# A pixart block with the router and the gated outputs token-major, gates spread as rows, and a new order of steps

**Trace summary.** How to read it: one execution, slowest core, us unless ns; L and a number is a source line. 1 busy time by engine, 2 the same in 40 slices (tenths; PEclk the granted TensorE clock), 3 DMA queues, 4 the chain that set the end, 5 groups by cost and what they waited for, 6 DMA issues and landing times.

```text
span 214.7 us, 4199 instructions
## 1 busy us (share of the span) xinstructions
PE 187.4 (87%) x1499; PEld 130.1 (61%) x1499; DVE 144.9 (67%) x376; ACT 134.8 (63%) x290; POOL 109.1 (51%) x118
## 2 busy tenths in 40 slices
PE   7599999999999599359988898889978898799994
PEld 7366745894464279146766575566736566575672
DVE  6757750466262488946888997788986887955442
ACT  4175579412587253437898777789677787579741
POOL 1477329013030045424699882688853887976010
PEclk9999999999999999859999999999999999969999
DMA  5990000000002710400444411264030543100011
GB/s 186 390 374 19 5 0 0 5 0 0 0 0 49 171 27 0 101 3 0 98 99 99 99 39 40 60 144 111 21 87 0 128 110 67 45 3 0 5 49 49
DMA packets 7413, 14.39 MB, mean 67 GB/s; under 512 B 1504, under 2 KB 2016, under 8 KB 7392
## 3 DMA queue, kind: packets, MB, share of 16 engines
q1 hardware_dynamic: 7392, 14.12, 24.5%
HBM read 5.20 MB, written 0.52 MB: 27 GB/s over the span
## 4 chain that ended last, share of the span: by engine, by line
PE 53%; DVE 19%; ACT 9%; DMA 8%; issue 5%; SPq 5%; POOL 1%; DVEq 0%; ACTq 0%
DMA diag<-slots 6%; PE banks L421 5%; PE banks L502 4%; PE banks L503 4%; SPq L1308 4%; PE banks L665 3%; PE banks L738 3%; PE banks L682 3%; PE banks L747 3%; PE banks L685 3%; PE banks L634 3%; DMA res<-in_x_dram 3%; PE banks L573 2%; DVE guard L985 2%; PE banks L626 2%
## 5 line engine op out<-in xcount | busy, mean ns | idle before, releaser
L1260 POOL TENSOR_TENSOR arena<-arena 128x512 f16<-128x512 f32 x64 | 73.2, 1164 | 33.9 <-ACT arena L1169 33.9
L1166 ACT ACTIVATE arena<-banks 128x512 f32<-128x512 f32 x64 | 39.2, 613 | 16.7 <-PE banks L685 16.4
L985 DVE TENSOR_REDUCE guard<-banks 128x4 f32<-128x512 f32 x64 | 40.6, 683 | 11.8 <-PE banks L665 11.4
L1169 ACT ACTIVATE arena<-banks 128x512 f16<-128x512 f32 x64 | 39.5, 617 | 0.0
L682 PE MATMUL banks<-diag,slots 128*128 128x512 f32 x64 | 31.2, 488 | 2.4 <-DVE guard_t L995 2.1
L665 PE MATMUL banks<-diag,slots 128*128 128x512 f32 x64 | 24.3, 446 | 6.1 <-DMA diag<-slots 4.6
L685 PE MATMUL banks<-guard_t,head_sel 128*128 128x128 bf16 x256 | 26.3, 227 | 0.0
L685 PEld LDWEIGHTS banks<-guard_t,head_sel 128*128 128x128 bf16 x256 | 15.0, 100 | 14.4 <-issue 12.0
L1104 ACT ACTIVATE arena<-banks,abias 128x128 f32<-128x128 f32 x56 | 15.8, 384 | 9.5 <-PE banks L503 7.9
L1252 POOL CAST vals<-vrest 128x512 bf16<-128x512 f32 x4 | 2.8, 707 | 31.5 <-DVE vrest L975 31.5
L665 PEld LDWEIGHTS banks<-diag,slots 128*128 128x128 f32 x64 | 11.3, 192 | 9.2 <-DMA diag<-slots 5.6
(11 more groups left out here) (158 smaller groups left out, 376.4 us busy)
## 6 DMA issues: line engine op xcount, KB each, us to landing
diag<-slots SPq DMA_DIRECT2D x48, 128.0 KB, 2.4
diag<-slots SPq DMA_DIRECT2D x32, 64.0 KB, 2.0
hidden_sb<-in_hidden_w_dram SPq DMA_DIRECT2D x1, 768.0 KB, 8.8
layer_sb<-in_layer_dram SPq DMA_DIRECT2D x1, 768.0 KB, 10.5
late_sb<-in_late_dram SPq DMA_DIRECT2D x1, 640.0 KB, 11.0
hidden_sb<-in_hidden_w_dram SPq DMA_DIRECT2D x1, 580.5 KB, 6.6
res<-in_x_dram SPq DMA_DIRECT2D x2, 256.0 KB, 4.2
arena<-in_ctx_turned_dram SPq DMA_DIRECT2D x1, 512.0 KB, 5.4
```

Of the source, the lines that this page charges most:

```text
L985: dve.tensor_reduce(guard[:, i % 2, c * HC:(c + 1) * HC], by_batch(bank(("scores", i, c))), AX_X, ALU.max, negate=True).then_inc(S["scores ...
L1166: act.activation(pf[:, n % PR, :], bank(("probs1", i, c)), ACT.Exp, scale=SCALE1)
L1169: act.activation(ph[:, i % 2, c, :], bank(("probs1", i, c)), ACT.Exp, scale=SCALE1)\
L1260: pool.tensor_tensor(pl[:, i % 2, c, :], pf[:, n % PR, :], ph[:, i % 2, c, :], ALU.subtract)\
```

**Timings so far.**

| what | value |
|---|---|
| time, median of 3 runs | 217.64 us (216.14 to 219.57) |
| the profiled execution: its time, its span | 216.46 us, 214.7 us |
| TensorE (PE) busy | 187.4 us (87%) |
| VectorE (DVE) busy | 144.9 us (67%) |
| ScalarE (ACT) busy | 134.8 us (63%) |
| GpSimd (POOL) busy | 109.1 us (51%) |
| mean granted TensorE clock | 0.976 |
| chain that ended last | PE 53%, DVE 19%, ACT 9%, DMA 8%, issue 5% |

**Computes.**

```python
# layer 0
nx = layer_norm(x, ln_gamma, ln_beta)
weights = softmax((nx @ Wq) @ (ctx @ Wk).T * H**-0.5)
combined = concat([nx, weights @ (ctx @ Wv), anchor])            # anchor = cond, by batch
router_probs = softmax(combined @ router_W + router_b)           # 3 experts
h = silu(einsum('btc,ecr->bter', combined, e_w1) + e_b1)
routed = sum((h @ e_w2 + e_b2) * router_probs[..., None])
g = sigmoid(silu(combined @ gate_w1 + gate_b1) @ gate_w2 + gate_b2)
x = x + g * (routed @ out_w + out_b)
# layer 1
shift_a, scale_a, gate_a, shift_m, scale_m, gate_m = split(silu(c) @ W_mod + b_mod)
q, k, v = split(modulate(ln(x), shift_a, scale_a) @ W_qkv + b_qkv)
x = x + gate_a[:, None] * (attention(q, k, v) @ W_proj + b_proj)
x = x + attention(ln(x) @ W_qc + b_qc, kv of ln(ctx)) @ W_cproj + b_cproj
h = gelu(modulate(ln(x), shift_m, scale_m) @ W_mlp1 + b_mlp1)
x = x + gate_m[:, None] * (h @ W_mlp2 + b_mlp2)
```

**Patch.** The router's logits are made token-major at once: for each batch the activations are the stationary operand and the three router columns the moving one, so the wide matmuls with three output rows, VectorE's bias addition on three partitions and the transposes of logits go; the anchor's and the router's bias come as rows from the `anchor` step, for all 128 tokens. The outputs of self attention's projection and of the MLP are made token-major, with the bias as a row that a matmul spreads; the gates are turned into rows over all tokens by transposes of broadcast columns (`gate_rows`, four times four), copied by ScalarE into the place of the first-layer weights, and VectorE multiplies the bank by them in place and then adds it to the residual. The steps `router`, `attn_y` and `last` go, `late_rows` and `gate_rows` come, `split` is cut in two. The whole list of steps has a new order. The diff, without the parts of the lists and of the bookkeeping that say nothing else:

```diff
+    ("stats", 0), ("v0_out", 0), ("warm", 6), ("kq_w",), ("kq_w_out",), ("norm", 0), ("stats", 1), ("hat_out", 0),
+    ("kq_out", 0), ("s0_out", 0), ("warm", 4), ("kq_out", 1), ("p0_t_out", 0), ("kq", 0), ("v0", 0), ("norm", 1),
+    ("hat", 0), ("kq", 1), ("v0", 1), ("s0", 0), ("p0", 0), ("hat_out", 1), ("stats", 2), ("begin", 0, 0),
+    ("anchor",), ("p0_t", 0), ("w2_t_out", 0), ("hat", 1), ("begin", 0, 1), ("ev_out", 0), ("stats", 3),
+    ("v0_out", 1), ("anchor_out",), ("s0_out", 1), ("norm", 2), ("ev", 0), ("hidden_out", 0, 0), ("split", 0),
+    ("hidden_out", 0, 1), ("probs_out", 0), ("s0", 1), ("p0", 1), ("w2_t", 0), ("w2_t_out", 1), ("row_cols_out",),
+    ("router_p", 0), ("begin", 0, 2), ("hidden", 0, 0), ("rows_out",), ("row_cols",), ("begin", 0, 3), ("w2_t", 1),
+    ("hidden_out", 0, 2), ("norm", 3), ("hat_out", 2), ("hidden_out", 0, 3), ("gate1_out", 0), ("hidden", 0, 1),
+    ("w2_out_out", 0), ("probs", 0), ("hidden_out", 0, 4), ("hidden", 0, 2), ("w2_out_out", 1), ("expert_out", 0),
+    ("gate1", 0), ("rows",), ("hat", 2), ("hidden", 0, 3), ("p0_t_out", 1), ("hidden_out", 0, 5), ("hat_out", 3),
+    ("gate2_out", 0), ("hidden", 0, 4), ("p0_t", 1), ("w2_out", 0), ("hidden_out", 1, 0), ("w2_out", 1),
+    ("hidden", 0, 5), ("ev", 1), ("late_rows",), ("late_rows_out",), ("split", 1), ("gate2", 0), ("expert_out", 1), ("expert", 0), ("hat", 3),
+    ("expert", 1), ("ev_out", 1), ("expert", 2), ("expert", 3), ("hidden_out", 1, 1), ("expert_out", 2),
+    ("probs", 1), ("hidden", 1, 0), ("hidden", 1, 1), ("hidden", 1, 2), ("mod",), ("expert_out", 3), ("hat", 4),
+    ("values", 0), ("hidden_out", 1, 2), ("gate1", 1), ("proj", 0), ("proj", 1), ("hidden", 1, 3), ("sel", 0, 0),
+    ("sel", 0, 1), ("delta", 0), ("sel", 0, 2), ("sel", 0, 3), ("stats", 4), ("sel", 1, 0), ("sel", 1, 1),
+    ("values", 1), ("sel", 1, 2), ("probs_out", 1), ("norm", 4), ("hidden", 1, 4), ("sel", 1, 3), ("hidden", 1, 5),
+    ("hat_out", 4), ("mod_out",), ("proj_out", 0), ("scores", 0, 0), ("proj_out", 1), ("sel_out", 0, 0),
+    ("scores", 0, 1), ("sel_out", 0, 1), ("values_out", 0), ("scores", 0, 2), ("sel_out", 0, 2), ("sel_out", 0, 3),
+    ("values", 2), ("router_p", 1), ("expert", 4), ("scores", 0, 3), ("sel_out", 1, 0), ("hidden_out", 1, 3),
+    ("sel_out", 1, 1), ("values_out", 1), ("gate1_out", 1), ("scores_out", 0, 0), ("expert", 5), ("sel_out", 1, 2),
+    ("scores_out", 0, 1)]
...
-    ("scores", 1, 0), ("scores", 1, 1), ("scores_out", 1, 0), ("scores", 1, 2), ("probs1", 0, 0),
-    ("probs1_out", 0, 0), ("scores_out", 1, 1), ("scores_out", 1, 2), ("scores_out", 1, 3), ("probs1", 0, 1),
-    ("probs1_out", 0, 1), ("scores", 1, 3), ("probs1", 0, 2), ("probs1_out", 0, 2), ("mix", -1), ("mix_out", -1),
-    ("probs1", 0, 3), ("probs1_out", 0, 3), ("guard_t_out", 1), ("guard_t", 1)]
+    ("scores", 1, 0), ("scores", 1, 1), ("scores", 1, 2), ("scores", 1, 3), ("scores_out", 1, 0),
+    ("scores_out", 1, 1), ("probs1", 0, 0), ("probs1", 0, 1), ("scores_out", 1, 2), ("scores_out", 1, 3),
+    ("probs1_out", 0, 0), ("probs1_out", 0, 1), ("probs1", 0, 2), ("mix", -1), ("probs1", 0, 3), ("guard_t", 1),
+    ("mix_out", -1), ("probs1_out", 0, 2), ("guard_t_out", 1), ("probs1_out", 0, 3)]
...
-    (0, 1): [("values", 2), ("sel_out", 1, 3)],
-    (0, 2): [("router_out", 1), ("hidden_out", 1, 5)],
-    (0, 3): [("probs", 1)],
-    (0, 4): [("guard_t_out", 0), ("values_out", 2)],
-    (0, 11): [("expert", 4), ("probs_out", 1), ("router_p", 1), ("expert_out", 4)],
-    (0, 13): [("expert", 5), ("expert", 6), ("expert", 7), ("expert_out", 5)],
-    (0, 14): [("expert_out", 6), ("expert_out", 7)],
-    (1, 3): [("gate2_out", 1)],
-    (1, 6): [("delta", 1)],
-    (1, 7): [("stats", 5)],
-    (1, 8): [("norm", 5), ("hat_out", 5)],
-    (1, 11): [("hat", 5)],
-    (1, 15): [("proj", 2)],
-    (1, 16): [("values", 3), ("proj_out", 2), ("proj", 3), ("sel", 2, 0)],
...
+    (0, 1): [("scores_out", 0, 2)],
+    (0, 2): [("guard_t", 0), ("values_out", 2), ("scores_out", 0, 3), ("expert", 6)],
+    (0, 3): [("expert_out", 4)],
+    (0, 7): [("expert", 7), ("sel_out", 1, 3), ("hidden_out", 1, 4)],
+    (0, 8): [("guard_t_out", 0), ("hidden_out", 1, 5)],
+    (0, 10): [("gate2", 1), ("expert_out", 5)],
+    (0, 13): [("expert_out", 6), ("expert_out", 7)],
+    (0, 14): [("gate_rows", 0), ("delta", 1)],
+    (0, 15): [("gate2_out", 1)],
+    (1, 3): [("stats", 5)],
+    (1, 4): [("gate_rows_out", 0)],
+    (1, 5): [("gate_rows", 1)],
+    (1, 8): [("gate_rows_out", 1), ("gate_rows_out", 2), ("norm", 5)],
+    (1, 10): [("gate_rows", 2)],
+    (1, 14): [("hat", 5)],
+    (1, 17): [("hat_out", 5)],
+    (1, 19): [("proj_out", 2)],
+    (2, 6): [("proj", 2), ("proj", 3), ("values", 3), ("sel", 2, 0), ("sel_out", 2, 0), ("sel", 2, 1),
+        ("proj_out", 3), ("sel", 2, 2)],
...
+    (9, 16): [("gate_rows", 3), ("sel_out", 6, 3)],
...
-        logit_t = arena0[:, 5120:5632]
         mlp_h = [arena0[:, 1024:3072], arena0[:, 3072:4096], arena0[:, 4096:5120]]
-        mlp_y = [arena0[:, 5120:5632], arena0[:, 5632:5888], arena0[:, 5888:6144]]
+        gate_rows = hidden_sb[:, 0:2 * NB * P].rearrange("p (a b n) -> p a b n", a=2, b=NB)
...
-                pe.matmul(o[0:E, (MH + 1) * NB:(MH + 2) * NB], rw[:, 2, :], c, start=True, stop=True)\
-                    .then_inc(S["anchor_made"], 1)
+                at = o[:, (MH + 1) * NB:(MH + 1 + E) * NB].rearrange("p (b e) -> p b e", e=E)
+                pe.matmul(at, col("router_b").to_broadcast([P, P]), ident[:, 0:E].unsqueeze(1)
+                          .to_broadcast([P, NB, E]), start=True, stop=False)
+                for b in range(NB):
+                    last = pe.matmul(at[:, b, :], cols_of("cond")[:, b:b + 1].to_broadcast([P, P]), rw[:, 2, :],
+                                     start=False, stop=(b == NB - 1))
+                last.then_inc(S["anchor_made"], 1)
...
-            def router_(g):
+            def probs_(g):
+
                 combined_ready(g)
-                o = claim(("router", g), "router_ready", g + 1, ALL)
-                pair(o[0:E, :], lambda k: rw[:, k, :], g).then_inc(S["router_made"], 1)
-
-            def probs_(g):
-                after(S["router_ready"], g + 1)
                 o = claim(("probs", g), "probs_centered", g + 1, ALL)
                 for j in range(HB):
-                    last = pe.transpose(o[:, j * E:(j + 1) * E], logit_t[0:E, j * P:(j + 1) * P], ident[0:E, 0:E])
+                    at = o[:, j * E:(j + 1) * E]
+                    pe.matmul(at, tok(x_hat_t, g * HB + j), rw[:, 0, :], start=True, stop=False)
+                    last = pe.matmul(at, tok(ev_t, g * HB + j), rw[:, 1, :], start=False, stop=True)
                 last.then_inc(S["probs_t_made"], 1)
...
+            def late_row(k):
+
+                return row_parts[:, (E + 1 + k) * P:(E + 2 + k) * P]
+
+            def late_rows_(_):
+
+                after(S["first_in"], 16)
+                o = claim("late_rows", "late_rows_ready", 1, ALL)
+                for j, name in enumerate(("b_proj", "b_mlp2")):
+                    last = pe.transpose(tok(o, j), col(name).to_broadcast([P, P]), ident[:, :])
+                last.then_inc(S["late_rows_made"], 1)
+
+            def gate_rows_(k):
+
+                after(S["mod_ready"], 1)
+                o = claim(("gate_rows", k), "gate_rows_ready", k + 1, ALL)
+                which, b0 = (2, 5)[k // 2], k % 2 * HB
+                for j in range(HB):
+                    last = pe.transpose(tok(o, j), mod[:, which, b0 + j:b0 + j + 1].to_broadcast([P, P]), ident[:, :])
+                last.then_inc(S["gate_rows_made"], 1)
+
             def attn_proj_(p):
                 a, b0, nb = OUTS[p]
                 after(S["late_in"], 16)
+                after(S["rows_split"], 2)
                 after(S["attn_t_ready"], p + 1)
-                if a == 0:
-                    o = claim(("attn_proj", p), "y_ready", y_turn["attn_proj_out", p], ALL)
-                    pe.matmul(o[:, 0:nb * P], wproj[a], within(attn_t, b0, nb), start=True, stop=True)\
-                        .then_inc(S["attn_proj_made"], 1)
-                    return
-
                 o = claim(("attn_proj", p), "res_ready", res_turn["attn_proj_out", p], ALL)
                 pe.matmul(by_batch(o)[:, 0:nb, :], share[:, :],
-                          row_parts[:, E * P:(E + 1) * P].unsqueeze(1).to_broadcast([P, nb, P]), start=True, stop=False)
+                          late_row(0 if a else 1).unsqueeze(1).to_broadcast([P, nb, P]), start=True, stop=False)
                 for j in range(nb):
                     last = pe.matmul(tok(o, j), tok(attn_t, b0 % HB + j), wproj[a], start=False, stop=(j == nb - 1))
                 last.then_inc(S["attn_proj_made"], 1)
-
-            def attn_y_(p):
-                a, b0, nb = OUTS[p]
-                after(S["y_ready"], y_turn["attn_proj_out", p])
-                o = claim(("attn_y", p), "res_ready", res_turn["attn_y_out", p], ALL)
```

(176 more changed lines are left out.)

90 lines of the change are left out of this document (17 added, 73 removed), and 14 rows, old and new, of the table END.

**Estimate beforehand.** TensorE was taken to bound the kernel. From 217.6 us, 3 for added work, less 6 for waits, 1.5 for clock and 1.5 for output chains gave 211.6; 1.5 for new waits and gate copies made 213.0 us, between 207.5 and 218.0.

**After the run.** The edit saved 5.4% of the run time.

| | before | after |
|---|---|---|
| median | 218.60 us (216.14 to 220.58) | 206.87 us (204.76 to 208.28) |
| ratio, 95% interval | | 0.946 (0.930 to 0.962) |
| the profiled execution: its time, its span | 216.46, 214.7 us | 205.56, 203.8 us |
| TensorE busy, idle in the span | 187.4, 27.3 us | 187.6, 16.2 us |
| mean granted clock | 0.976 | 0.992 |

The kernel became 5.4% faster, 11.7 us by the medians; 2% had been forecast. Ratios, here and in the experiments, go by undisturbed runs, so they can differ by about a percent from the ratio of the medians.

The account below looks back on a forecast made before the run.

Parts of the forecast that it names:

- What bounds it: Whole kernel: TensorE bounds it, nearly never idle between 20 and 70 us and later losing time to single waits.
- TensorE's added work: Router, gates and outputs: 7.5 us of TensorE instructions removed, 10.6 us added, so about 3 us more to do.
- The two waits: After the first layer, TensorE's waits of 5.4 us (normalised rows) and 2.2 us (first diagonal transfer): 6 us gained.
- the 5.4 us wait of before: After the first layer, TensorE stands for the normalised rows of batches 4 to 7; most of it was to go.
- The clock: Stretch of the two waits, granted clock 0.83: 13.9 us of matmul time would be 11.6 at full clock; 1.5 counted back.
- new waits: Order that differs everywhere, together with gate copies on ScalarE in the attention loop: a loss of 1.5 us.
- The output chains: Two layer transitions and the end: transposes between two VectorE steps vanish, about 0.5 us each, 1.5 us together.
- The way to the other side: Sixteen items: four scores wait for VectorE's reductions, half a microsecond lost each; about 220 us, 0.12 for slower by over 2%.

**Why the prediction was wrong.**

The main cause: the change took TensorE's idle time from 27.3 to 16.2 us in the profiled executions, 11.1 us, which is the whole gain of the span (214.7 to 203.8 us), and it did so because order and forms were changed together. With the new order and the old forms the kernel took 222.45 us, 1.024 times the time of before (its four runs spread from 218.30 to 223.74 us, so no gain, and a loss of 0 to 3%); with the new forms and the old order 1.020 times; with the new forms, the old order and only the last part of the list renewed, 1.003 times; with both, 0.946. With the new forms, the new part of the list up to item 2 alone took the kernel from 1.020 to 0.974. The form that the order needs most is that of the outputs: the kernel after with only the old output chains put back was at 0.997, with only the old router at 0.965 (0.957 to 0.973, which overlaps the interval after of 0.930 to 0.962).

Point by point.

- **What bounds it** was right: TensorE, by single waits. The busy time hardly moved (187.4 to 187.6 us).
- **TensorE's added work, forecast as 3 us, was under-sized.** The groups removed had 7.2 us (4.0 for the wide router, 0.8 for its transposes, 2.4 for transposes of outputs); those added have 5.6 for the token-major router, 2.7 for the anchor's rows, 2.8 for transposes of gates and bias rows and 1.5 more for bias matmuls, together 12.6 us: 5.4 us more. The matmuls of the output projections and of the MLP's output, whose form changed too, fell from 13.0 to 12.3 us. The narrow matmuls with three columns were priced at 0.12 us each and took 0.16. The total shows none of it, since two falls stand against it. One is that the group of first score matmuls fell from 24.3 to 20.4 us of busy time. That goes with the item order and not with the forms or the clock: the group had 24.2 to 24.4 us in every kernel that runs most or all items in the old order, and 20.4 to 21.6 in every one with the new. (Four in a row overlap one another, 1.07 us together at 107.79 us of the kernel after, where three and a single one took 0.96 and 0.47 us before. Such overlap makes sums of groups rough.) The other is the clock, told below.
- **The two waits, forecast to give back 6 us,** were read rightly: between the first scores and item 0's output TensorE's idle time fell by 5.8 us. The move of the second half's experts and delta ahead is the cause: with it alone undone, the 5.4 us wait of before came back as one of 5.1 us, and the kernel was at 0.973 instead of 0.946, about 6 us.
- **The clock, forecast to give back 1.5 us,** was read rightly and sized too small. Over the whole span the granted clock was 0.976 before and 0.992 after, so 5.2 and 1.6 us of full-speed time were missing; an estimate from these two figures is that up to 3.5 us of matmul time came back. The 28.5 us between the first scores and item 0's output, at 0.88 before, ran at 1.00.
- **The step that failed is the rest of the order, put down as a loss of 1.5 us for new waits.** It was a gain. Outside the stretch of the two waits TensorE's idle time fell by 5.2 us: between the outputs of items 0 and 15 from 10.7 to 7.7 us, and in the first 20 us from 4.6 to 2.5 us. The later part was tried by an experiment: with the list of before from item 3 on, the kernel lost 2.9%, of which one wait of 2.5 us for a bank at the end belonged to the pairing of old end and new forms. For the first 20 us no cause is shown. Of the 2.1 us, 1.4 are a wait for the transfer of ctx; it was absent after, but 1.6 us long in the kernel with only the old outputs, whose list is the same there, so it differs between kernels or executions with the same order.
- **The output chains, forecast as 1.5 us, were mis-sized because they were priced as hops.** The hop itself was small: from the start of the gating to the end of the addition to the residual the first transition took 2.2 us before and 1.4 us after, 0.8 us less where 0.5 was forecast for each. But in the new order its loss cost 5% (0.997 against 0.946), about 11 us. In the profiled executions, 8.8 us apart, the items took 104.9 us instead of 97.4 and the end 16.9 instead of 14.9. At the first transition VectorE's four normalising instructions then fell on two subtractions of GpSimd and took 2.79 us instead of 1.12, TensorE stood 2.8 us, and the granted clock of the ten microseconds around was 0.75, the lower level of 1.2 GHz for part of the time. That is read from the traces; how much of the 11 us is the collision and how much the clock was not separated.
- **The way to the other side, four scores in a row that wait for VectorE, did not come.** VectorE's idle time before the score reductions, ended by those matmuls, fell from 11.4 to 5.4 us, and the four matmuls in a row took TensorE less busy time than before.

Adding terms was the error behind these steps: each change was priced in the order of before, where the forms alone are worth nothing (1.003). That the new order without the shorter chain asks for its rows too early fits the waits, 10.2 us for normalised rows with all old forms against 4.0 us after. One rival was not tried: what the old forms lose in the new order also depends on where their extra steps (the router's logits, the transposes of gated outputs) are put in. So 1.024, 0.997 and 0.965 are the prices of these places and not the best that the old forms can have.

**What to carry to other kernels.**

When engines run fixed lists that meet in semaphores, a chain's length and the places of the steps that wait for it are one design: take them apart before you believe either, and expect a shorter chain to give nothing until the list is laid anew. Price a new order by the bottleneck engine's idle time stage by stage, with small gaps added up; here the one big wait shrank by 4.2 us (5.4 to 1.2), and gaps of which none was above 2.2 us gave the other 6.9 us. Cut the stages at the same step in both kernels, and set busy time beside idle time: up to the first scores TensorE idled 2.3 us less than before, and still they started 0.7 us later, for it had 3.1 us more to do. After changing what releases a buffer, look for the claim that now comes ahead of its release: one such bank made TensorE wait 2.5 us.

**What the hardware showed.**

VectorE's float32 normalising instruction of 128x128 took 333 to 1225 ns with a median of 342 ns, in one kernel and for one shape. This is the line, kernel after:

```profile
L865 DVE TENSOR_SCALAR hat<-res,moments,rstd x32: 333/342/1225, 8.4 to 194.9; 128x128 f32<-128x128 f32 x32
```

The long ones lie where GpSimd subtracts tiles (1.16 us each); with GpSimd nearly idle four of them took 1.12 us together (from 120.57 us in the kernel after), and beside two subtractions 2.79 us in the kernel with the old outputs. Two cases of the kernel after, each the instructions of VectorE and then GpSimd's subtractions:

```profile
183.55 2.31 DVE L865 TENSOR_SCALAR hat<-res,moments,rstd 128x128 f32<-128x128 f32 x2 [1.81 <-POOL rstd L1234]
183.50 3.38 POOL L1277 TENSOR_TENSOR arena<-arena 128x512 f16<-128x512 f32 x3
...
178.61 1.36 DVE L865 TENSOR_SCALAR hat<-res,moments,rstd 128x128 f32<-128x128 f32 x4
177.96 1.16 POOL L1277 TENSOR_TENSOR arena<-arena 128x512 f16<-128x512 f32 x1
```

The Trainium skill, "SBUF — State Buffer", section "SBUF: two separate sides", says that the two engines take a shared pair of ports as an exclusive lock for a whole instruction, whichever starts first, and that the other blocks; for VectorE this holds in a mode that uses two ports, or with two inputs in SBUF. The trace agrees in part: two instructions that came 0.05 us behind the start of a subtraction took 2.31 us together, as long as two subtractions; but four that came 0.65 us behind one took only 1.36 us, 0.24 more than with GpSimd nearly idle. Whether the instruction ran in such a mode no trace here shows, and no run moved the subtractions away, so the cause of the long ones is read and not shown by an experiment.
